# Two columns of nearly every block of router rows taken from the table in SBUF by one-hot products and masked sums

### Which function is being tuned?

```python
# x: (6250, 256); 200,000 edges (src, dst); 131,072 router edges and a self loop for each node
x = x + segment_sum(h[dst], src)                 # h = layernorm(x) @ W.T + b
xn = layernorm(x)
h = (xn @ W_gat).reshape(M, HEADS, NUM_EXPERTS)  # 4 heads, 4 experts
e = leaky_relu(a_src[src] + a_dst[dst], 0.2)     # router edges and loops
alpha = softmax of e over the edges of each dst
scores = layernorm(segment_sum(h[src] * alpha, dst) + b_gat).mean over heads
w, idx = softmax(top_2(scores))
out = x + sum over experts of gate * (gelu(xn @ W1 + b1) @ W2 + b2)
```

### Which lines change?

Blocks 1 to 34 gather 28 columns instead of 30. Their last two columns are picked from the table in SBUF: for each, VectorE builds a one-hot from the low 7 bits of the row number, TensorE transposes it, ScalarE copies it to SBUF, TensorE multiplies it with the table (1,200 columns in three products, into PSUM), and VectorE keeps the one wanted row of 50 by a mask on the high bits and a sum. The work for block k+1 is done at the end of block k on VectorE and inside the experts' program on TensorE and ScalarE. Low and high parts of the row numbers are copied aside once. The first chunk of three blocks is unrolled out of the loops on VectorE and TensorE.

```diff
@@ -130,6 +130,8 @@
...
+    PICKS = 2
...
+        scratch = sb("scratch", [P, 64 * HQ // 2 + P * HQ // 2 + (RAW_W[1] + 1) // 2])
+        oh_hi = scratch[:, 0:64 * HQ // 2].bitcast(BF16).rearrange("p (q c) -> p q c", q=HQ)
+        oh_lo = scratch[:, 64 * HQ // 2:(64 + P) * HQ // 2].bitcast(BF16).rearrange("p (q c) -> p q c", q=HQ)
+        junk = scratch[:, (64 + P) * HQ // 2:].bitcast(BF16)[:, 0:RAW_W[1]]
+        products = scratch[:, 0:NBP * ROW].rearrange("p (n f) -> p n f", f=ROW)
+        picked_rows = scratch[:, NBP * ROW:NBP * ROW + PICKS * ROW].rearrange("p (m f) -> p m f", f=ROW)
...
-        step_iota = sb("step_iota", [P, C_STEPS[1]])
+        step_iota = sb("step_iota", [P, max(C_STEPS[1], 2 * PICKS * P, 4 * P)])
+        low_hot = step_iota[:, 0:PICKS * P].rearrange("p (m c) -> p m c", m=PICKS)
+        low_hot_t = step_iota[:, PICKS * P:2 * PICKS * P].rearrange("p (m c) -> p m c", m=PICKS)
...
+        pick_at = stats[:, :, :].rearrange("p n s -> p (n s)")
+        LISTED = GG * NCH - 1
+        low_of = pick_at[:, 0:LISTED * PICKS]
+        high_of = pick_at[:, LISTED * PICKS:2 * LISTED * PICKS]
+        listed = lambda a: a[:, 0:LISTED * GW].rearrange("p (b q) -> p b q", q=GW)[:, :, GW - PICKS:GW]
...
+        ps_pick = ps[:, 4 * 512:4 * 512 + NBP * ROW]
...
             for g in range(GG):
-                gather_block(0, g, GW, True)
+                gather_block(0, g, GW - PICKS if g else GW, True)
             with pool.Fori(1, NCH - 1) as i:
                 for g in range(GG):
-                    gather_block(i, g, GW, False)
+                    gather_block(i, g, GW - PICKS, False)
             for g in range(GG):
-                gather_block(NCH - 1, g, block_width(NCH - 1, g), False)
+                gather_block(NCH - 1, g, GW - PICKS if g < GG - 1 else LAST_W, False)
...
-            def expert_chunk(i, tiles, first, blocks):
+            def expert_chunk(i, tiles, first, blocks, picks=()):
...
+                    if e in picks:
+                        act.wait_ge(low_turned, (i - 1) * GG + e + 1)
+                        nc.scalar.activation(low_hot_t, bank(7)[:, 0:PICKS * P].rearrange("p (m c) -> p m c", m=PICKS),
+                                             ACT.Copy).then_inc(low_copied, 1)
...
                         nc.scalar.activation(expo, expo, ACT.Exp).then_inc(block_exp, 1)
 
             expert_chunk(0, REST, True, False)
-            with act.Fori(1, NCH + 1) as i:
-                expert_chunk(i, CHT, False, True)
+            with act.Fori(1, NCH) as i:
+                expert_chunk(i, CHT, False, True, range(GG))
+            expert_chunk(NCH, CHT, False, True, range(1))
             act.wait_ge(run_expo, 1)
...
-            def expert_chunk(i, tiles, first):
+            def pick(j, m):
+                pe.wait_ge(rows_chosen, j * PICKS + m + 1)
+                flat_table = table.rearrange("p n f -> p (n f)")
+                for a in range(0, NBP * ROW, 512):
+                    b = min(a + 512, NBP * ROW)
+                    last = nc.tensor.matmul(ps_pick[:, a:b], low_hot_t[:, m, :], flat_table[:, a:b], start=True, stop=True)
+                last.then_inc(rows_picked, 1)
+
...
+                    j = (i - 1) * GG + e
+                    if e in rest:
+                        for m in range(1, PICKS):
+                            pick(j - 1, m)
+                    if e in picks:
+                        pe.wait_ge(low_ready, j + 1)
+                        for m in range(PICKS):
+                            last = nc.tensor.transpose(bank(7)[:, m * P:(m + 1) * P], low_hot[:, m, :], ident[:, :])
+                        last.then_inc(low_turned, 1)
                     pe.wait_ge(act_done, (i * EXP + e + 1) * FC)
                     if not (first and e == 0):
                         pe.wait_ge(y_copied, i * EXP + e)
...
+                    if e in picks:
+                        pe.wait_ge(low_copied, j + 1)
+                        pick(j, 0)
 
             expert_chunk(0, REST, True)
-            with pe.Fori(1, NCH + 1) as i:
-                expert_chunk(i, CHT, False)
+            expert_chunk(1, CHT, False, range(GG), range(1, GG))
+            with pe.Fori(2, NCH) as i:
+                expert_chunk(i, CHT, False, range(GG), range(GG))
+            expert_chunk(NCH, CHT, False, range(1), range(2))
...
+                    if low.shape[1] > 1:
+                        for where, index in ((low_of, low), (high_of, at)):
+                            done(V.tensor_copy(where.rearrange("p (b m) -> p b m", m=PICKS), listed(index)))
                     done(V.scalar_tensor_tensor(out=at, in0=low, scalar=float(NBP), in1=at, op0=ALU.mult, op1=ALU.add))
...
-            def router_block(i, g, more, width=GW):
+            def router_block(i, g, more, width=GW, picked=True, prepares=True):
...
                 rows = edge_ring[:, g, 0:width, :]
-                dve.wait_ge(gat_in[g], i * (16 * GW) + 16 * width)
+                if prepares:
+                    for m in range(PICKS):
+                        last = V.tensor_scalar(low_hot[:, m, :], iota_c[:, :], low_of[:, bass.ds((k + 1) * PICKS + m, 1)], None, ALU.is_equal)
+                    last.then_inc(low_ready, 1)
+                dve.wait_ge(gat_in[g], i * (16 * (GW - PICKS)) + 16 * (width - PICKS if picked and g else width))
+                if picked:
+                    dve.wait_ge(rows_chosen, k * PICKS + 1)
+                    V.tensor_copy(rows[:, GW - PICKS:GW, :], picked_rows)
                 if more:
                     V.tensor_copy(gat_slot[:, g, :], edge_idx[:, bass.ds((k + GG) * GW, GW)]).then_inc(slot_ready, 1)
...
                 assert waits[0] == BLOCK_WAITS
+                if prepares:
+                    for m in range(PICKS):
+                        at = k * PICKS + m
+                        dve.wait_ge(rows_picked, at + 1)
+                        dve.wait_ge(rows_chosen, at + 1)
+                        V.scalar_tensor_tensor(out=products, in0=iota_c[:, 0:NBP].unsqueeze(2).to_broadcast([P, NBP, ROW]),
+                                               scalar=high_of[:, bass.ds((k + 1) * PICKS + m, 1)],
+                                               in1=ps_pick.rearrange("p (n f) -> p n f", f=ROW),
+                                               op0=ALU.is_equal, op1=ALU.mult).then_inc(rows_masked, 1)
+                        dve.wait_ge(rows_masked, at + 1)
+                        V.tensor_reduce(picked_rows[:, m, :], products.rearrange("p n f -> p f n"), axis=AX.X, op=ALU.add).then_inc(rows_chosen, 1)
 
             dve.wait_ge(table_stored, 16)
-            with dve.Fori(0, NCH - 1) as i:
+            dve.sem_inc(rows_chosen, 1)
+            for g in range(GG):
+                router_block(0, g, True, GW, g > 0)
+            with dve.Fori(1, NCH - 1) as i:
                 for g in range(GG):
                     router_block(i, g, True)
 
             for g in range(GG):
-                router_block(NCH - 1, g, False, block_width(NCH - 1, g))
+                router_block(NCH - 1, g, False, block_width(NCH - 1, g), g < GG - 1, g == 0)
```

More of the change, by code:

```diff
@@ L132, in gnn_ffn_kernel @@
     BLOCK_WAITS = 9
+    PICKS = 2
+    PREPS = GG * NCH - 2
     NODE_PARTS = (0, 16, NB)
@@ L232, in gnn_ffn_kernel @@
         onehot = mid[:, :].rearrange("p (r t c) -> p r t c", r=RING, t=WIN)
-        junk = sb("junk", [P, RAW_W[1]], BF16)
+        scratch = sb("scratch", [P, 64 * HQ // 2 + P * HQ // 2 + (RAW_W[1] + 1) // 2])
[4 more added lines that the diff above has]
+        picked_rows = scratch[:, NBP * ROW:NBP * ROW + PICKS * ROW].rearrange("p (m f) -> p m f", f=ROW)
         yst = mid[:, :].rearrange("p (s n c) -> p s n c", s=2, n=CHT)
-        step_iota = sb("step_iota", [P, C_STEPS[1]])
+        step_iota = sb("step_iota", [P, max(C_STEPS[1], 2 * PICKS * P, 4 * P)])
+        low_hot = step_iota[:, 0:PICKS * P].rearrange("p (m c) -> p m c", m=PICKS)
+        low_hot_t = step_iota[:, PICKS * P:2 * PICKS * P].rearrange("p (m c) -> p m c", m=PICKS)
         xn = flat[:, 0:4 * D].rearrange("p (u c) -> p u c", u=2)
@@ L254, in gnn_ffn_kernel @@
         zero_bf = sb("zero_bf", [P, P], BF16)
-        oh_hi = sb("oh_hi", [P, HQ, 64], BF16)
-        oh_lo = sb("oh_lo", [P, HQ, P], BF16)
         digit_axis = sb("digit_axis", [P, P])
@@ L351, in gnn_ffn_kernel @@
         gat_in = [s(f"gat_in{g}") for g in range(GG)]
+        low_ready, low_turned, low_copied = s("low_ready"), s("low_turned"), s("low_copied")
+        rows_picked, rows_masked, rows_chosen = s("rows_picked"), s("rows_masked"), s("rows_chosen")
         xc_in, up_done, act_done, down_done, y_copied = (s("xc_in"), s("up_done"), s("act_done"),
@@ L649, in _ @@
                            allow_small_or_imprecise_dtypes=True).then_inc(consts, 1)
-            nc.gpsimd.iota(step_iota[:, :], [[1, C_STEPS[1]]], base=0, channel_multiplier=0,
+            nc.gpsimd.iota(step_iota[:, 0:C_STEPS[1]], [[1, C_STEPS[1]]], base=0, channel_multiplier=0,
```

(4 more changed lines are left out.)

### Where does the old version spend its time?

The page is one execution under the profiler, slowest core; times in us unless marked ns, Lnnn a source line. Parts: engine busy times, 40 slices in busy tenths (PEclk is TensorE's granted clock), DMA queues, the critical chain, the costliest instruction groups (busy, mean ns, idle before and its releaser), DMA issues.

```text
span 3682.4 us, 50262 instructions
## 1 busy us (share of the span) xinstructions
PE 2496.6 (68%) x8581; PEld 1541.0 (42%) x8581; DVE 2058.2 (56%) x5644; ACT 1424.8 (39%) x4241; POOL 2636.3 (72%) x2760
## 2 busy tenths in 40 slices
PE   3777767776767766667666668776557676576746
PEld 2444444454444444444444445443334333343425
DVE  8868788877776777777767653323222222323246
ACT  4357666654444444444444313222122221222214
POOL 3467777777777777777777767777777777777761
PEclk8878999888888888888888868998888888898978
DMA  5134444444444444444444442222212222222236
GB/s 160 45 105 116 116 115 114 115 110 115 116 116 116 116 115 116 116 116 116 115 115 115 125 121 74 50 47 41 45 35 45 46 45 41 40 45 41 50 127 251
DMA packets 183449, 346.81 MB, mean 94 GB/s; under 512 B 50076, under 2 KB 115813, under 8 KB 183248
## 3 DMA queue, kind: packets, MB, share of 16 engines
q0 software_dynamic: 111008, 238.19, 26.9%
q1 hardware_dynamic: 70976, 105.23, 8.0%
q10 hardware_dynamic: 1264, 1.11, 0.1%
HBM read 284.17 MB, written 60.17 MB: 94 GB/s over the span
## 4 chain that ended last, share of the span: by engine, by line
POOL 39%; DMA 23%; issue 18%; DVE 7%; PE 7%; SPq 4%; ACT 1%; DVEq 0%; POOLq 0%; ACTq 0%
POOL big L707 28%; DMA gathered<-h_d,big 22%; POOL gathered L692 10%; PE ps L1046 4%; SPq L540 4%; POOL big L724 1%; DVE big L1469 1%; PE ps L967 1%; ACT junk L768 1%; DVE big L1158 1%; DVE big L1159 1%; DVE big L1198 1%; PE ps L989 0%; DVE big L1188 0%; DVE big L1742 0%
## 5 line engine op out<-in xcount | busy, mean ns | idle before, releaser
L692 POOL DMA_INDIRECT gathered<-h_d,big x1564 | 1485.3, 950 | 493.3 <-issue 279.4
L1046 PE MATMUL ps<-gathered,mid 128*128 x3512 | 1275.5, 499 | 572.3 <-SPq L537 336.5
L707 POOL DMA_INDIRECT big<-tab_d,big x1073 | 1021.4, 952 | 327.0 <-issue 327.0
L1046 PEld LDWEIGHTS ps<-gathered,mid 128*128 128x128 f32 x3512 | 723.5, 228 | 942.2 <-issue 813.1
L1084 PE MATMUL ps<-late,weights 128*128 128x512 f32 (+1 forms) x832 | 411.0, 645 | 390.2 <-ACT gathered L893 383.4
L1469 DVE TENSOR_TENSOR big<-big,ps 128x280 f32 x878 | 387.7, 442 | 373.0 <-PE ps L1046 357.8
L757 ACT ACTIVATE ps<-big 128x576 f32<-128x576 f32 (+3 forms) x342 | 222.2, 650 | 668.7 <-DVEq L1509 606.4
L1598 DVE COPY big<-flags 128x30 int32 x33 | 6.4, 192 | 797.0 <-DMA big<-tab_d,big 797.0
L1446 DVE SCALAR_TENSOR_TENSOR mid<-ps,big,step_rows 128x256 f32<-128x256 f32 x878 | 415.1, 473 | 37.9 <-DVE big L1159 22.8
L1084 PEld LDWEIGHTS ps<-late,weights 128*128 128x128 f32 x832 | 166.9, 216 | 610.5 <-ACT gathered L893 413.8
L1093 PE MATMUL ps<-weights,gathered 128*128 128x256 f32 x1568 | 391.1, 392 | 39.1 <-ACT gathered L893 39.1
(11 more groups left out here) (307 smaller groups left out, 1935.6 us busy)
## 6 DMA issues: line engine op xcount, KB each, us to landing
gathered<-h_d,big POOLq DMA_INDIRECT x1564, 2.8
y_d<-mid SPq DMA_DIRECT2D x48, 512.0 KB, 2.8
big<-tab_d,big POOLq DMA_INDIRECT x1073, 2.4
sums_d<-big SPq DMA_DIRECT2D x35, 360.0 KB, 2.3
weights<-y_d SPq DMA_DIRECT2D x12, 1024.0 KB, 9.5
h_d<-gathered SPq DMA_DIRECT2D x25, 280.0 KB, 2.2
xT_d<-gathered SPq DMA_DIRECT2D x25, 256.0 KB
big<-in_x SPq DMA_DIRECT2D x3, 2048.0 KB, 10.2
```

Source lines behind the costliest of these rows:

```text
L692: nc.gpsimd.indirect_dma_start(gathered[:, n % RING, t, :], None, h_d[:, :], bass.IndirectOffsetOnAxis(ap=tile_cols[c][:, at:at + 1], axis ...
L707: nc.gpsimd.indirect_dma_start(edge_ring[:, g, q, :], None, tab_d[:, :], bass.IndirectOffsetOnAxis(ap=gat_slot[:, g, q:q + 1], axis=0)).th ...
L1046: last = nc.tensor.matmul(ps_step[k % PRING], onehot[:, k % RING, t, :], flat[:, bass.ds(slot + t * DX, DX)], start=(t == 0), stop=(t == W ...
```

### What were the times without the change?

| | before |
|---|---|
| median of 3 runs | 3687.11 us (3686.65 to 3687.81) |
| profiled execution: own time, span | 3684.18 us, 3682.4 us |
| PE busy | 2496.6 us (68%) |
| DVE busy | 2058.2 us (56%) |
| ACT busy | 1424.8 us (39%) |
| POOL busy | 2636.3 us (72%) |
| mean granted TensorE clock | 0.847 of full speed |

### What was expected?

GpSimd's router gathers were taken to bound the kernel: 68 fewer at 1.256 us take off 85.4 us, 1.5 us is added for index copies and code fetches, giving 3603 us, 8 in 10 between 3597 and 3618.

### Faster or slower?

New time over old: 1.0248, so slower.

The changed kernel takes 3778.94 us (3774.96 to 3784.21) against 3687.46 us beside it: ratio 1.0248, 95% interval 1.0231 to 1.0266, so 2.5% slower. The gathers did get fewer; what they waited for did not.

The account below looks back on a forecast made before the run.

Parts of the forecast that it names:

- What GpSimd sets, and what a gather is worth: Router gathers: GpSimd sets the pace at 1.256 us per gather, so 68 fewer gathers take 85.4 us off.
- The expert loop "under 105.5 us": Loop through ScalarE and TensorE: four experts and three blocks of picks take 98 us, under 105.5 us of gathers.
- 13 us as the way to lose: Expert loop: the kernel ends slower if each pick's hand-overs add 13 us to an expert.
- 9 us a block: VectorE's added masks, sums and two one-hots: 9 us allowed per block, against a wait of 27.25 us ahead of one.
- The forecast's rival: Expert loop: hand-overs make a chunk 118 us instead of 113, about 55 us over eleven chunks, 3742 us; slower: chance 0.04.

### Why was the prediction wrong?

It was forecast that the change would take 85 us off, to 3603 us, since GpSimd set the pace with 1.256 us per gather and 68 gathers went, while the added work on TensorE was to fit into its idle time. Measured were 3779 us, 2.5% slower.

**What GpSimd sets, and what a gather is worth: right.** A gather kept its 944 ns. With the same picks in another order the kernel took 3597.5 us, 85.9 us faster than before, within a microsecond of 68 x 1.256 us. So the forecast gain was there, and the price of the gathers was not the mistake. In the kernel as changed those gathers were worth nothing: gathering the 68 columns in addition left the time where it was, 3779.9 us.

**The expert loop "under 105.5 us": wrong, and this is the step that failed.** For a chunk (four experts and three blocks) the forecast gave TensorE four experts of 19.65 us and 6 to 7 us per block for the picks with their hand-overs, 98 us, under the 105.5 us of the 84 gathers. Of the 6 to 7 us, 5 were the products and transposes, which left 1 to 2 us for waiting on other engines. The products were priced well: a pick took 2.28 us at the full granted clock, against 2.2. But TensorE stood 7.9 us per block, 23.8 us a chunk, in the middle of an expert and waited for VectorE, and its busy time rose from 75.6 to 94.9 us a chunk, 6.4 us per block, part of it by the clock (below). With 0.8 us of other waits a chunk took 119.5 us. That is 13.6 us per block over four times 19.65; the forecast had named 13 us as the way to lose, for the hand-overs alone. With the clock kept (107.2 us a chunk, below) the same figure is 9.5 us, so that 13 came so close is in part luck.

**Why TensorE stood.** Both picks use one place in PSUM. The second pick's product, put behind the expert's first half, could start only when VectorE had masked and summed the first one; VectorE, in its program, did that only behind the block's recurrence. The PSUM place is free once the mask has read it, but the program lets the second product wait for the sum too: of the stop of 4.16 us the sum takes 3.04. A wait for the mask alone was not tried. The transposes for the next block, put behind the second pick, waited for its mask and sum and the next one-hot. So the expert's second half hung on two trips to VectorE of 4.5 us each (mask 1.46 us, sum 3.04 us). The forecast allowed VectorE 9 us a block, which it used (its busy time rose by 9.1 us a block), but set that against VectorE's idle time. It is not VectorE's load that counts: with the order alone changed VectorE stayed as busy (56.9 against 56.6 us a chunk), TensorE's waits for it fell from 23.8 to 9.3 us a chunk, and the kernel took 3597.5 us, 85.9 us less than before the change. With the sum cut to 5 of 50 rows, which shortens both trips, it took 3601.9 us. With one pick per block instead of two it took 3641.6 us, 41.9 us less than before the change and nearly all that 34 gathers could give.

**The clock: not in the forecast, and larger than the loss.** Behind each of the five stops of the chunk shown the granted clock was 0.50 to 0.56, so mostly at the lower level, 1.2 GHz, and the same pick took 4.37 us instead of 2.28, the same eight products 3.3 us and more instead of 1.99. With the stops filled with products that nobody reads, and nothing else changed, the granted clock stayed at 1.00, a chunk took 107.2 us and the kernel 3642.8 us: 136 us less than with the stops empty, and 41 us less than before the change. So the slower clock behind the stops turned what would have been a gain of 1.1% into a loss of 2.5%. The Trainium skill, in "TensorE: Matmul & The Clock Gate" (Part 1: The HAM clock gate), says that the array's clock is at 1.2 GHz unless the engine has been busy of late; the trace agrees, with 0.50 granted in the pick behind a stop of 4.16 us and 1.00 where the stop was filled. The kernel before had idle TensorE time too (37.5 us a chunk at a mean clock of 0.85), but there it cost nothing, since GpSimd set the pace.

**From the chunk to the end.** The forecast's rival put a chunk of 118 us at 3742 us, and a chunk of 119.5 us came out at 3779. It counted from GpSimd's 113 us for every chunk. The experts start late in this stage, with the first exponential at 2271.6 us in both kernels, and before the change they caught up: from the first block of one chunk to that of the next took 77.0 us (2271.7 to 2348.6) before, and 121.6 us (2271.5 to 2393.1) after. That is 44.6 us more. The next ten chunks took 1128.7 us before and 1194.6 us after, 65.9 us more. In the last chunk, which has fewer picks, the first to the last exponential took 63.8 us before and 47.9 us after, 15.8 us less. The sum, 94.7 us, is within 0.1 us the delay of the last store of sums; the work behind it kept its length within 2 us.

The main cause is thus the order of the picks in TensorE's program, with five stops for VectorE inside the four experts of a chunk, and the clock that falls behind them: 119.5 us a chunk, where the gathers need 105.5. That the stops are what makes the clock fall is shown by filling them; a chunk with a kept clock and only one stop per block was not tried.

### What carries over to other kernels?

When work is moved from the engine that sets the pace to one with idle time, follow the added instructions through that engine's program and ask at each what it waits for: once that engine's loop takes longer than the old pacer's, a round trip to another engine inside it costs its whole length, however idle the other engine is. Put the partner's answer where the partner is already waiting for something else, so that the trip is hidden; here the same work in another order moved the time from 3779 to 3597 us. For TensorE, add to a stop of 4 to 5 us the products behind it that run at half clock: here 23.8 us of stops a chunk brought some 12 us more by the clock (119.5 us a chunk with the stops empty, 107.2 with them filled).

### What did the runs show of the hardware?

A sum that strides through the table (24 results of 50 values each, 1,200 elements, neighbours 24 elements apart) took 3.04 us, 2.5 ns an element, and 0.394 us with 120 elements (5 of the 50 rows), while the mask over the same 1,200 elements, out of PSUM, took 1.46 us. In the changed kernel a reduction over 1,073 elements that lie side by side took 1.26 us:

```profile
L1607 DVE TENSOR_REDUCE small<-flags 128x1 f32<-128x1073 f32 x1 | 1.3, 1264 | 0.0
```

The runs don't separate the stride from the 24 results. The Trainium skill, in "VectorE: DVE Perf Modes" (Rules for kernel authors), calls this operation the slowest of the engine's and expects 1x of it, by the page one result per cycle. At the page's clock of 0.96 GHz that is an estimated 1.12 us for 1,073 elements and 1.25 us for 1,200; the measured 1.26 us is near the first, the 3.04 us is more than twice the second.

The granted clock of a chunk went with TensorE's stops: 0.83 with five stops of 4.2 to 5.2 us, 0.95 with two of 4.7 us (other order) and with five of up to 2.8 us (short sum), and 1.00 with the stops filled.
